# A graph layer beside attention: a count matrix of edges, or gathered rows summed in windows

## The diff under test

The count matrix, its transposes, its split and its product with the rows are gone. Each normalised row, times 1024, is written to device memory as 512 high 16-bit values followed by the 512 16-bit values of the rest. The 20,000 edges stay in 160 tiles of 125. The nodes are cut into 20 windows of 62 or 63; for each, GpSimd fetches the rows of ten edge tiles (a step; a window may have more than one) into a ring of ten buffers by indirect DMA, VectorE makes a 125 x 63 mask per edge tile, and TensorE sums both halves, in four blocks of 128 features, into one bank, with a ninth small matmul for the degrees. The windows, and the ten products with the layer's weights, stand at fixed places between the steps of values, attention and projection. The statistics of the rows move from ScalarE to VectorE, small parameters are loaded by rows and transposed, and SBUF is laid out anew.

```diff
-    EH = 6
+    EH = 10
+    NWIN = 2 * NT
+    HALF = ((0, 63), (63, 62))
+    WINDOW_AT = [("v", 9), ("qk", 0, 5), ("it", 0, 4), ("it", 0, 8), ("qk", 1, 5), ("it", 1, 1), ("it", 1, 4),
+                 ("it", 1, 8), ("qk", 2, 5), ("it", 2, 0), ("it", 2, 3), ("it", 2, 7), ("qk", 3, 5), ("it", 3, 0),
+                 ("it", 3, 2), ("it", 3, 6), ("it", 3, 8), ("att", 9), ("proj", 2), ("proj", 5)]
+    PRODUCT_AT = [("it", 0, 2), ("it", 0, 10), ("it", 1, 3), ("it", 1, 10), ("it", 2, 1), ("it", 2, 8), ("it", 3, 1),
+                  ("it", 3, 7), ("proj", 1), ("proj", 7)]
...
 GpSimd
+            gp.wait_ge(bounds_ready, 1)
+            gp.wait_ge(ld["x16_out"], 32 * 3)
+            filled(gp, ("hT", C - 1, 2))
+            def rows_of(w):
+                gp.reg_load(place_, bounds[w:w + 1, 0:1])
+                count = gp.value_load(bounds[w:w + 1, 1:2], min_val=1, max_val=STEPS)
+                with gp.Fori(0, count) as _i:
+                    gp.reg_add(turn, turn, 1)
+                    tile_ = gp.snap(place_, min_val=0, max_val=ET - EH)
+                    def set_index(b):
+                        gp.wait_ge(used_row[b], turn)
+                        nc.gpsimd.tensor_copy(idx[:, b:b + 1], icol[:, bass.ds(tile_ + b, 1)]).then_inc(idx_set[b], 1)
+                    set_index(0)
+                    for b in range(EH):
+                        gp.wait_ge(idx_set[b], turn)
+                        if b + 1 < EH:
+                            set_index(b + 1)
+                        else:
+                            gp.sem_inc(rounds_set, 1)
+                        gp.indirect_dma_start(out=ring[:, b, :], out_offset=None, in_=d_x16,
+                                              in_offset=bass.IndirectOffsetOnAxis(ap=idx[:, b:b + 1], axis=0)
+                                              ).then_inc(got[b], 16)
+                    gp.reg_add(place_, place_, EH)
...
 VectorE
-                        nc.vector.tensor_scalar(ohd[:, b, :], iota[:, 0:128], float(t * T),
-                                                dcol[:, bass.ds(tile_ + b, 1)], ALU.add, ALU.is_equal)
-                        nc.vector.tensor_scalar(ohs[b][:, :], iota[:, :], scol[:, bass.ds(tile_ + b, 1)], None,
-                                                ALU.is_equal).then_inc(oh_ready[b], 1)
+            def low16(j):
+                for t in tiles(j):
+                    ve.wait_ge(x_scaled, t + 1)
+                    nc.vector.tensor_tensor(x16[:, t, D:2 * D], xin[:, t, :], x16[:, t, 0:D],
+                                            ALU.subtract).then_inc(x16_ready, 1)
+            def masks(at_):
+                for w in windows_at(at_):
...
+                        for b in range(EH):
+                            ve.wait_ge(used_row[b], turn)
+                            nc.vector.tensor_scalar(oh[:, b, 0:width], iota[:, 0:width], float(w // 2 * T + first),
+                                                    dcol[:, bass.ds(tile_ + b, 1)], ALU.add,
+                                                    ALU.is_equal).then_inc(oh_ready[b], 1)
...
 TensorE
-                    for j, (c0, cn) in enumerate(CH):
-                        ins = nc.tensor.matmul(banks[j][0:T, 0:cn], ohd[:, b, 0:T], ohs[b][:, c0:c0 + cn],
-                                               start=start and b == 0, stop=stop and b == EH - 1)
...
-                            nc.tensor.matmul(banks[c][:, 0:cn], xh[:, s, k], ath[:, s, 0:cn], start=(s == 0),
-                                             stop=False)
-                            ins = nc.tensor.matmul(banks[c][:, 0:cn], xl[:, s, k], ath[:, s, 0:cn], start=False,
-                                                   stop=(s == NT - 1))
...
+            def window(w):
+                u, (first, width) = w // 2, HALF[w % 2]
+                bank = begin(("agg", w))
+                nc.tensor.matmul(bank[:, 0:C * width], iota[:, 0:128], zero16[:, 0:1].to_broadcast([T, C * width]),
+                                 start=True, stop=False, skip_group_check=True)
+                count = pe.value_load(bounds[w:w + 1, 1:2], min_val=1, max_val=STEPS)
+                with pe.Fori(0, count) as _i:
+                    pe.reg_add(turn, turn, 1)
+                    pe.reg_add(landed, landed, 16)
+                    for b in range(EH):
+                        pe.wait_ge(oh_ready[b], turn)
+                        pe.wait_ge(got[b], landed)
+                        for c in range(C):
+                            for k in range(2):
+                                nc.tensor.matmul(bank[:, c * width:(c + 1) * width],
+                                                 ring[:, b, k * D + c * 128:k * D + (c + 1) * 128], oh[:, b, 0:width],
+                                                 start=False, stop=False, skip_group_check=True)
+                        nc.tensor.matmul(bank[0:1, DEG:DEG + width], one16[:, 0:1], oh[:, b, 0:width], start=False, stop=False,
+                                         skip_group_check=True).then_inc(used_row[b], 1)
+                nc.tensor.matmul(bank[:, 0:C * width], iota[:, 0:128], zero16[:, 0:1].to_broadcast([T, C * width]),
+                                 start=False, stop=True, skip_group_check=True).then_inc(psum_filled, 1)
+            def gnn(place_):
+                for w in windows_at(place_):
+                    window(w)
+                for u in products_at(place_):
+                    evacuated(pe, ("agg", 2 * u + 1))
+                    bank = begin(("degc", u))
+                    product(bank[0:T, 0:1], [(degr[0:1, u % 2, :], ident[0:1, 0:1])]).then_inc(psum_filled, 1)
+                    bank = begin(("gnn", u))
+                    product(bank[0:T, :], [(aggT[:, u % 2, c, :], gwT[:, c, :]) for c in range(C)]
+                            ).then_inc(psum_filled, 1)
```

More of the change, by code:

```diff
@@ new lines, in build, with windows_at, products_at, plan_gnn @@
+    PRODUCT_AT = [("it", 0, 2), ("it", 0, 10), ("it", 1, 3), ("it", 1, 10), ("it", 2, 1), ("it", 2, 8), ("it", 3, 1),
+                  ("it", 3, 7), ("proj", 1), ("proj", 7)]
+    def windows_at(place_):
+        return [w for w in range(NWIN) if WINDOW_AT[w] == place_]
+    def products_at(place_):
+        return [u for u in range(NT) if PRODUCT_AT[u] == place_]
+    work = (0, 1, 2, 3, 4)
+    KV, ATT, AGG = 5, 6, 7
+    DEG = 256
+    plan = PsumPlan()
+    def plan_gnn(place_):
+        for w in windows_at(place_):
+            plan.add(("agg", w), (AGG,))
+        for u in products_at(place_):
+            plan.add(("degc", u), work)
+            plan.add(("gnn", u), work)
@@ L91, in build @@
     plan.add("edge_cols")
     plan.add("edge_range")
[L93 to L109, removed]
+    plan.add("params")
@@ L110, in build, with plan_qk @@
+    for k in range(C):
+        plan.add(("gWT", k))
     for j in range(3):
         for c in range(C):
-            plan.add(("hT", c, j))
+            plan.add(("hT", c, j), (0, 1, 2, 3, 4, 5))
     for t in range(NT):
-        plan.add(("v", t))
-    work = (0, 1, 2, 3, 4, 5)
+        plan.add(("v", t), work)
+        plan_gnn(("v", t))
     qk_groups = [(n, w) for n in range(3) for w in range(2)]
-    before_last, after_last = qk_groups[:2], qk_groups[2:]
-    for n, w in qk_groups:
-        plan.add(("qk", 0, n, w), work)
+    def plan_qk(p, js):
+        for j in js:
+            plan.add(("qk", p, *qk_groups[j]), work)
+            plan_gnn(("qk", p, j))
@@ L121, in plan_attention @@
     def plan_attention(p, t):
         if t % 2:
-            plan.add(("att", p, t // 2), (7,))
+            plan.add(("att", p, t // 2), (ATT,))
+    plan_qk(0, range(6))
     for p in range(PAIRS):
@@ L129, in build @@
                 plan.add(("qf", p, t), work)
-            else:
-                for n, w in (before_last if p < PAIRS - 1 else ()):
-                    plan.add(("qk", p + 1, n, w), work)
+            elif p < PAIRS - 1:
+                plan_qk(p + 1, range(2))
             if t >= 1:
@@ L136, in build @@
                 if t == NT:
-                    plan.add(("kv", p), (6,))
+                    plan.add(("kv", p), (KV,))
                 plan.add(("qT", p, t - 1), work)
-        for n, w in (after_last if p < PAIRS - 1 else ()):
-            plan.add(("qk", p + 1, n, w), work)
+            plan_gnn(("it", p, t))
+        if p < PAIRS - 1:
+            plan_qk(p + 1, range(2, 6))
     for t in range(NT):
         plan_attention(PAIRS - 1, t)
+        plan_gnn(("att", t))
     for t in range(NT + 1):
@@ L145, in build @@
             plan.add(("attT", t), work)
+        if t == NT - 1:
+            for c in range(C):
+                plan.add(("h2T", c, 0), work)
         if t >= 1:
             plan.add(("proj", t - 1), work)
+            plan_gnn(("proj", t - 1))
     for n in range(4):
-        if n < 3:
+        if 0 < n < 3:
             for c in range(C):
@@ L194, in build @@
-    wqkl = at("wqkl", [128, C, 2 * D], F32R, o_x)
```

(202 more changed lines are left out.)

686 lines of the change are left out of this document (281 added, 405 removed).

## The program it belongs to

```python
xn = layernorm(x)
# graph layer: mean over incoming edges, then a 512 x 512 product
agg = segment_sum(xn[src], dst, 1250)
deg = maximum(segment_sum(ones, dst, 1250), 1)
gnn = xn + alpha * ((agg / deg[:, None]) @ W.T + b)
# mixer: layer norm, linear attention of 8 heads with 256 exp features, MLP
h = layernorm(xn) * g1 + be1
q, k, v = split(h @ Wqkv + bqkv)
qf, kf = exp(q @ P - rowmax), exp(k @ P - rowmax)
attn = (qf @ (kf.T @ v)) / (qf @ sum(kf))
y = xn + attn @ Wproj + bproj
mix = y + gelu(layernorm(y) * g2 + be2 @ W1 + b1) @ W2 + b2
x = x + gnn + mix
# every row goes through one of 8 matrices, chosen by its first feature
out = x + layernorm(x) @ W_ffn[bin]
```

## Baseline

| what | before |
| --- | --- |
| median of 3 | 717.83 us |
| profiled execution | 723.61 us, span 721.9 us |
| TensorE matmul busy | 649.2 us (90%), 3479 matmuls |
| VectorE busy | 400.4 us (55%) |
| ScalarE busy | 260.1 us (36%) |
| GpSimd busy | 73.0 us (10%) |
| mean granted TensorE clock | 0.953 of full speed |
| chain that ended last | TensorE 79%, VectorE 9%, ScalarE 4%, DMA 2% |

### Profiler output for the unedited kernel

How to read it: one execution, slowest core, us unless ns; L and a number is a source line. 1 busy time by engine, 2 the same in 40 slices (tenths; PEclk the granted TensorE clock), 3 DMA queues, 4 the chain that set the end, 5 groups by cost and what they waited for, 6 DMA issues and landing times.

```text
span 721.9 us, 9836 instructions
## 1 busy us (share of the span) xinstructions
PE 649.2 (90%) x3479; PEld 505.7 (70%) x3479; DVE 400.4 (55%) x878; ACT 260.1 (36%) x530; POOL 73.0 (10%) x106
## 2 busy tenths in 40 slices
PE   3997998989999888999999999799899999954995
PEld 2664665678575667989989899776587787932442
DVE  6989999854313445757566477235574351423111
ACT  0485833162101805645454455031643141300110
POOL 2035000000000000000000000000200100103672
PEclk9999999999999999999999999679999999985999
DMA  7404400000039000000000088000300006384662
GB/s 166 125 1 142 143 1 1 1 0 1 1 88 301 12 1 0 1 1 2 1 1 1 1 208 253 1 0 1 118 0 1 0 5 226 105 294 149 222 189 82
DMA packets 20943, 51.43 MB, mean 71 GB/s; under 512 B 5839, under 2 KB 6047, under 8 KB 20024
## 3 DMA queue, kind: packets, MB, share of 16 engines
q1 hardware_dynamic: 17779, 41.44, 19.0%
q0 software_dynamic: 3120, 9.38, 4.2%
HBM read 35.45 MB, written 16.21 MB: 72 GB/s over the span
## 4 chain that ended last, share of the span: by engine, by line
PE 79%; DVE 9%; issue 4%; ACT 4%; DMA 2%; POOL 1%; DVEq 0%; POOLq 0%; SPq 0%; ACTq 0%; PEldq 0%
PE bank L1141 27%; PE bank L1133 20%; PE bank L1172 14%; PE bank L1149 6%; PE bank L1277 5%; PE bank L1224 3%; PE bank L1226 3%; DMA ys<-y_rows,token 1%; DVE st L810 1%; DVE nmax L975 1%; ACT hn L635 1%; DVE kT L961 1%; DVE w2l L1045 1%; DVE gl L1038 1%; PE bank L1351 1%
## 5 line engine op out<-in xcount | busy, mean ns | idle before, releaser
L1172 PE MATMUL bank<-ohs,ohd 125*125 125x500 bf16 x540 | 104.8, 355 | 15.7 <-DVE ohs L876 12.6
L1172 PEld LDWEIGHTS bank<-ohs,ohd 125*125 125x125 bf16 x540 | 70.6, 142 | 49.5 <-DVE ohs L876 16.8
L876 DVE TENSOR_SCALAR ohs<-iota,scol 125x1252 bf16<-125x1252 f16 x180 | 98.9, 549 | 0.0
L741 ACT ACTIVATE ering<-bank,nmax 125x256 f32<-125x256 f32 x160 | 62.7, 478 | 50.3 <-DVE nmax L975 36.0
L563 POOL TENSOR_SCALAR nmean<-mv 125x4 f32<-125x4 f32 (+1 forms) x6 | 1.8, 304 | 565.8 <-DVE mv L813 565.8
L874 DVE TENSOR_SCALAR ohd<-iota,dcol 125x128 bf16<-125x128 f16 x180 | 50.1, 278 | 7.5 <-PE bank L1172 4.4
L975 DVE TENSOR_REDUCE nmax<-bank 125x2 f32<-125x512 f32 x80 | 51.2, 682 | 1.0 <-PE bank L1133 0.8
L1133 PE MATMUL bank<-kv,eqT 128*125 128x65 f32 x320 | 46.5, 300 | 4.5 <-DVE attn L943 3.6
L1133 PEld LDWEIGHTS bank<-kv,eqT 128*125 128x125 f32 x320 | 45.1, 219 | 5.8 <-DVE attn L943 4.5
L1133 PE MATMUL bank<-fw,yT 128*128 x104 | 48.3, 610 | 0.3 <-issue 0.2
L1277 PE MATMUL bank<-v,ering 125*128 125x65 f32 x320 | 42.7, 277 | 5.5 <-ACT ering L741 5.5
(11 more groups left out here) (223 smaller groups left out, 1347.7 us busy)
## 6 DMA issues: line engine op xcount, KB each, us to landing
fw<-in_L_ffn_W SPq DMA_DIRECT2D x2, 2048.0 KB, 11.0
fw<-in_L_ffn_W SPq DMA_DIRECT2D x4, 1024.0 KB, 9.4
acc<-in_x SPq DMA_DIRECT2D x1, 2240.0 KB
xn_kept<-xn SPq DMA_DIRECT2D x1, 2240.0 KB
hn_kept<-hn SPq DMA_DIRECT2D x1, 2240.0 KB
hn<-hn_kept SPq DMA_DIRECT2D x1, 2240.0 KB
xn<-xn_kept SPq DMA_DIRECT2D x1, 2240.0 KB
acc<-acc_kept SPq DMA_DIRECT2D x1, 2240.0 KB
```

Of the source, the lines that this page charges most:

```text
L741: e = nc.scalar.activation(ering[:, 2 * (t % 2) + w, i * NF:(i + 1) * NF], bank[0:T, i * NF:(i + 1) * NF], ACT.Exp, bias=nmax[:, g % 4, i: ...
L876: nc.vector.tensor_scalar(ohs[b][:, :], iota[:, :], scol[:, bass.ds(tile_ + b, 1)], None, ALU.is_equal).then_inc(oh_ready[b], 1)
L1172: ins = nc.tensor.matmul(banks[j][0:T, 0:cn], ohd[:, b, 0:T], ohs[b][:, c0:c0 + cn], start=start and b == 0, stop=stop and b == EH - 1)
```

## Expected

The prediction took TensorE to bind where the change acts. From 718 us it took 198 for the front and added 110 for window matmuls and products and 12 for side work and lost overlap: 642 us, range 612 to 690.

## On the chip

Change in run time: +4.8%.

The changed kernel takes 754.63 us (median of four, 750.36 to 755.92; a fifth execution on record took 758.91), the kernel before 720.22 us beside it; the ratio is 1.0481, 95% interval 1.0412 to 1.0549. The profiled execution has a span of 748.6 us.

What follows compares the result with a forecast made beforehand.

Steps and rivals of the forecast that it cites:

- ten products with the layer's weights: TensorE's products of rows with the layer's weights: the only part of the front to stay, 34.7 us.
- a few us of waits: Among the attention steps: the window matmuls' 63 to 72 us were rounded up to 75 us for waits.
- The front: Everything until the values are done: estimated to end at about 70 us instead of 268, giving back about 198 us.
- barely hidden: GpSimd's gathers among the attention steps: 13 us a window plus the landing, against about 18 us between windows.
- the price of the small matmuls: TensorE's window sums among the attention steps: 1,800 matmuls at 35 to 40 ns, 63 to 72 us, 75 with waits.
- The rival named beforehand: Gathers at 2.3 us space windows 23 us apart; kernel ends at about 740 us; chance 0.05 for slower by over 1%.

## Review

### Why the prediction was wrong

**The main cause.** The forecast was 642 us, the time 754.6. The kernel became slower because TensorE waits for GpSimd's gathers between the steps of attention. With rows fetched for the first window only, and all matmuls kept, the kernel took 681.4 us instead of 754.6, well below the 720 us before the change: the gathers cost 73 us, for which the forecast's sum held a few us of waits, and without them the change would have been a gain.

**What was right.** The front was sized well: the values are done at 72 us where 70 was forecast and 268 measured before, 196 us won. The ten products with the layer's weights cost 37.0 us of matmuls as against 34.7 before. Everything behind the projection stayed as it was, within 4 us of 215.

**The step that failed first** was the sentence that the gathers are "barely hidden": 13 us a window plus the landing, against about 18 us between windows. Its first side was too small, and its second was a mean where the single distances decide.

- A gather was taken as 1.0 us, from the indirect DMAs of the last stage, and 0.3 for the copy of its index. In the loop it took 1.24 us, the copy 0.20 and the pause behind it 0.18, 1.61 us in the timeline. A window of ten is then 16.1 us plus a landing of 5.5, not 13 plus the 3.6 that the gathers of the last stage took to land. With half as many bytes a row a gather took 1.23 us instead of 1.24, so the price does not hang on the bytes. Nor does VectorE make it: the 82 gathers with no VectorE instruction beside them took 1.22 us at the median, and so did the 75 that had one for over half their length. Why the price is above the 0.99 of the last stage, no run shows.
- "About 18 us between windows" was near as a mean: with rows fetched once, and so almost without these waits, windows start 19.7 us apart on average. But single distances run from 7.3 to 34.4 us. The ring holds rows for one window only. In a long gap GpSimd fills it and stops, 109.9 us in all; in a short gap TensorE stops, 58.3 us in all. Time lost on one side is not made up on the other. The three windows that stand closest behind another (the sixth, tenth and fourteenth, 10.5, 7.3 and 7.3 us after its start) hold 42 of the 58.3 us, and the first window 7.5. Moving three of the twenty windows 8 us earlier took the wait from 58.3 to 36.5 us and the kernel to 740.8 us.
- The 5.6 MB of weights and rows loaded for the projection share the DMA with the gathers in flight. The fourteenth window took 34.8 us in their company, 27.1 of it waiting; with the loads moved behind it 17.2, but then the next window took 24.5 and the kernel 763.4 us.

**The step that failed second** was the price of the small matmuls, 35 to 40 ns for each of 1,800. The 1,600 wide ones were cheaper, 29 ns. The 200 ninth ones, with a single column of weights, cost about 0.2 us each: an edge tile takes 0.46 us with it and 0.23 by eight wide ones alone. Twenty windows without waits, 5.0 us each, come to 100 us where 75 stood in the sum. Doing the ninth once a window saved 41 us when no gathers were waited for (681.4 to 640.4 us; 38 by the ratios to the kernel before, as the two ran on different chips), and only 6 (754.6 to 748.4 us; 9 by the ratios) when they were, for then TensorE reached the next rows sooner and waited 88.8 us for them instead of 58.3.

The two terms together are the miss: without the repeated gathers and nine of ten ninth matmuls the kernel takes 640.4 us, where 642 was forecast. That the figures meet so closely is in part luck: the wide matmuls came out cheaper than priced, and that run still has the first window's wait and one degree matmul a window.

**The rival named beforehand** met the time and missed the price. It had gathers of 2.3 us all told that set the pace throughout: windows 23 us apart, the last one summed near 520 us, the end at 740. The last window did end at 515 us, and gathering took 22 us a window on average (62.4 us for the first gather to 507.8 for the last, over 20 windows). But a gather took 1.61 us, and GpSimd stood idle for 109.9 us between them; the 22 us come from the places of the windows in attention and the waits in them. That the two agree is luck. The chance of a slower kernel was put at 0.05, though the forecast's own margin, 18 us against 13 plus a landing of 3.6, was under 2 us.

**The clock.** Where TensorE waits its clock falls too. From 348 to 384 us, with TensorE busy 8.9 of 36 us, the granted clock was 0.56 on average, so for most of it at the lower level of 1.2 GHz, and eight wide matmuls took 0.57 us instead of 0.41. From the values to the end of attention it was 0.84, with rows fetched once 0.92. With rows fetched once the profiled span fell by 67.6 us: 49.6 are waits for gathers (58.3 to 8.7), 7.5 the rest of the windows, 8.4 lie between the windows and 2.1 outside. The 8.4 are the clock and not the traffic of the gathers: of the nineteen stretches between windows twelve take the same time to 0.1 us in both kernels, and in the seven others the longer one has the lower clock (16.8 us at 0.76 against 13.1 at 1.00 behind the sixth window).

### What to carry to other kernels

When work is moved under another stage, compare the two engines gap by gap and not by their means: with a buffer of one step, every gap longer than the producer's time is lost to it, and every shorter one stops the consumer. Where the margin of such a comparison is a tenth of the step, as here, the case that it fails deserves more than a chance of one in twenty. A saving on the consumer's side is worth little until the producer is ahead: doing the degree matmul once a window gave 6 to 9 us behind the gathers and about 40 without them.

### What the runs showed of the hardware

- An indirect gather of 125 rows took GpSimd 1.24 us with rows of 2 KB and 1.23 us with rows of 1 KB, though the median landing fell from 5.5 to 4.1 us. This fits the Trainium skill, "DMA: Bandwidth & Descriptors", section "SWDGE vs HWDGE vs iDMA", by which software on GpSimd's cores computes the descriptors of such a DMA; no run here varied the number of rows.
- Wide 16-bit weight loads of 128 columns last 98 ns but start 29 ns apart, and matmuls of 63 columns behind them keep the same pace. The Trainium skill, "TensorE: Matmul & The Clock Gate", section "Back-to-back issue gap", gives about 25 ns as the floor for up to 64 columns, and the trace is close to it. One load of a single column among them, 79 ns long, does not overlap its neighbours, and with its matmul costs about 0.2 us. What in the array makes it so, no run shows.
- Loads of 5.6 MB by another queue stretched the landing of a gather from a median of 5.5 us to as much as 24.0.
- With the gathers 159 GB/s moved beside TensorE, without them 3, and a stretch of attention at a granted clock of 1.00 took 12.2 us both times.
